# First three scans ahead of the second direction's sums, row copies on VectorE, GpSimd's first product held

### What does this kernel compute?

```python
u = _causal_conv_silu(x, conv_w, conv_b)
x_dbl = jnp.einsum('bdl,kd->bkl', u, xproj_w)
delta = jnp.einsum('dr,brl->bdl', dtproj_w, x_dbl[:, :r])
Bm = x_dbl[:, r:r + n]
Cm = x_dbl[:, r + n:]
delta = jax.nn.softplus(delta + dt_bias[None, :, None])
A = -jnp.exp(A_log)
dA = jnp.exp(jnp.einsum('bdl,dn->bdln', delta, A))
dBx = jnp.einsum('bdl,bnl,bdl->bdln', delta, Bm, u)
h = _ssm_scan(dA, dBx)
y = jnp.einsum('bdln,bnl->bdl', h, Cm)
y = y + Dp[None, :, None] * u
return y * jax.nn.silu(z)
```

### What does the change do?

VectorE copies the second direction's row tile from PSUM, which ScalarE did. VectorE does scans 0 to 2 ahead of the copy of the skip tile and the second direction's sums, and ScalarE does decays 0 to 2 ahead of that direction's exponentials, and decays 3 to 5 right behind them. The sums go by halves of 512 columns, with their rounded value in PSUM bank 3, so TensorE's first transposes into banks 3 and 4 wait until it is read. GpSimd's first product waits until VectorE has both halves of du; its second step no longer waits until the d of the second direction are read.

```diff
             def dbx_step(g, dr):
                 gp.wait_ge(b_in[g % RING], 16 * (g // RING + 1))
-                if g == 1:
-                    for h in range(NH):
-                        for th in range(2):
-                            wait_read(gp, f"d1{h}{th}")
                 for h in range(NH):
-                    gp.wait_ge(du_ok, NH * dr + h + 1)
+                    gp.wait_ge(du_ok, NH * dr + (NH if g == 0 else h + 1))
...
                 if k < DA_BANKS:
-                    sc.wait_ge(edge_ok, k + 1)
+                    sc.wait_ge(edge_ok, (1, 3, 2)[k])
...
-            silu_z(0)
-            silu_z(1)
-            copy_rows(1, 0)
-            silu_z(2)
-            silu_z(3)
-            copy_rows(1, 1)
+            for q in range(2 * NH):
+                silu_z(q)
             sc.preload_act_table(ACT.Exp)
+            sc.wait_ge(a_ok, 1)
+            for k in range(DA_BANKS):
+                decay(k)
             for h in range(NH):
                 exp_abs(1, h)
-            sc.wait_ge(a_ok, 1)
-            for k in range(DA_BANKS):
+            for k in range(DA_BANKS, 2 * DA_BANKS):
                 decay(k)
...
-                decay(4 * g + 3)
                 if g:
+                    decay(4 * g + 3)
                     for b in (6, 7):
                         weigh(g - 1, b)
-                if g < STEPS - 1:
+                if 0 < g < STEPS - 1:
                     decay(4 * g + 4)
-                if g == 0:
-                    decay(5)
...
                 if g == 0 and b < 4:
                     wait_read(pe, held_at_scan[HT_BANK + b // 2])
+                    pe.wait_ge(rest_ok, 3 * NH)
...
+            def add_max(dr, h, th):
+                _, rest = soft[dr][h]
+                ve.wait_ge(abs_ok, 2 * NH * dr + 2 * h + th + 1)
+                src = to_read(ve, f"d{dr}{h}{th}")
+                was_read(f"d{dr}{h}{th}", ve.scalar_tensor_tensor(rest[:, half(th)], src, 0.0, rest[:, half(th)],
+                                                                  ALU.max, ALU.add))
...
+            def add_rest_1(h):
+
+                e, rest = soft[1][h]
+                rounded = bank[:, HT_BANK, :]
+                ve.wait_ge(exp_abs_ok, NH + h + 1)
+                for th in range(2):
+                    link(ve.tensor_scalar(rounded, e[:, half(th)], 1.0, -1.0, ALU.add, ALU.add))
+                    ve.tensor_tensor(rest[:, half(th)], e[:, half(th)], rounded, ALU.subtract).then_inc(rest_ok, 1)
+                    ve.wait_ge(rest_ok, NH + 2 * h + th + 1)
+                    add_max(1, h, th)
+
+            def copy_rows_1(th):
+                src = to_read(ve, f"x1_{th}")
+                ve.wait_ge(one_rows_ok, 1)
+                was_read(f"x1_{th}", ve.tensor_scalar(rows[0:XM, 1, half(th)], src[0:XM, :], one_rows[0:XM, :], None,
+                                                      ALU.add))
...
-            for dr in range(2):
+            def take_c(dr):
                 evacuate(f"c{dr}", c_col[:, dr, :, :], lambda ap: tiles(ap[:, 0:B * QUAD], B)[:, :, C0 - QUAD:C0 - QUAD + N])
-            for k in range(DA_BANKS):
+
+            for th in range(2):
+                copy_rows_1(th)
+            take_c(0)
+            for k in (0, 2, 1):
+                if k == 1:
+                    take_c(1)
                 wait_read(ve, held_at_scan[k])
                 clear_edge(k, 0)
+            for k in range(DA_BANKS):
+                scan(k)
+            evacuate("skip", acc[:, :, :], lambda ap: tiles(ap, VB))
+            wait_read(ve, "skip")
             for h in range(NH):
-                add_rest(1, h)
-            evacuate("skip", acc[:, :, :], lambda ap: tiles(ap, VB))
+                add_rest_1(h)
...
-                    if g or i < 3:
+                    if g:
                         scan(k)
```

More of the change, by code:

```diff
@@ L1291, in clear_edge, with add_rest @@
                 ve.memset(tiles(bank[:, k, :], HB)[:, :, edge:edge + 1], 0.0).then_inc(edge_ok, 1)
-            def add_rest(dr, h):
-                e, rest = soft[dr][h]
-                ve.wait_ge(exp_abs_ok, NH * dr + h + 1)
+            def add_max(dr, h, th):
[4 more added lines that the diff above has]
+                                                                  ALU.max, ALU.add))
+            def add_rest(h):
+                e, rest = soft[0][h]
+                ve.wait_ge(exp_abs_ok, h + 1)
                 link(ve.tensor_scalar(rest, e, 1.0, -1.0, ALU.add, ALU.add))
                 ve.tensor_tensor(rest, e, rest, ALU.subtract).then_inc(rest_ok, 1)
-                ve.wait_ge(rest_ok, NH * dr + h + 1)
+                ve.wait_ge(rest_ok, h + 1)
                 for th in range(2):
[L1301 to L1304, removed]
+                    add_max(0, h, th)
+            def add_rest_1(h):
[12 more added lines that the diff above has]
+                                                      ALU.add))
             def add_log(h):
@@ L1346, in _ @@
             for h in range(NH):
-                add_rest(0, h)
+                add_rest(h)
             for h in range(NH):
```

### What does the profiler show before the change?

The page is one execution under the profiler, slowest core; times in us unless marked ns, Lnnn a source line. Parts: engine busy times, 40 slices in busy tenths (PEclk is TensorE's granted clock), DMA queues, the critical chain, the costliest instruction groups (busy, mean ns, idle before and its releaser), DMA issues.

```text
span 332.8 us, 5709 instructions
## 1 busy us (share of the span) xinstructions
PE 303.8 (91%) x1801; PEld 190.6 (57%) x1801; DVE 288.5 (87%) x495; ACT 254.5 (76%) x476; POOL 198.4 (60%) x134
## 2 busy tenths in 40 slices
PE   6999969899999999899999999999999999889980
PEld 5544446566555565455444554465665667588980
DVE  2787889999999999999999999987978998872573
ACT  2569999998999989899999999975777768422351
POOL 7600519999999999889898988441100000470254
PEclk9999979999999999999999999999999999979996
DMA  6996321131323233323233220000000000015010
GB/s 158 313 297 174 135 64 63 65 127 65 127 74 118 84 106 128 126 64 128 80 111 109 81 65 0 1 3 0 0 2 2 2 0 3 19 40 153 9 31 27
DMA packets 15362, 26.24 MB, mean 79 GB/s; under 512 B 1955, under 2 KB 8892, under 8 KB 15332
## 3 DMA queue, kind: packets, MB, share of 16 engines
q1 hardware_dynamic: 14564, 24.76, 23.9%
q0 software_dynamic: 768, 1.11, 1.1%
HBM read 23.49 MB, written 2.51 MB: 78 GB/s over the span
## 4 chain that ended last, share of the span: by engine, by line
PE 43%; DVE 23%; POOL 16%; issue 11%; ACT 3%; DMA 1%; POOLq 0%; SPq 0%; DVEq 0%; ACTq 0%
DVE arena L1331 18%; PE bank L781 17%; POOL arena L462 14%; PE bank L1027 5%; PE bank L825 4%; PE bank L1191 3%; PE bank L1199 3%; DVE acc L1341 2%; PE bank L1046 2%; PE bank L847 2%; PE bank L813 2%; PE bank L923 1%; DMA cw<-in_L_attn_convb_w 1%; PE bank L970 1%; POOL delta L444 1%
## 5 line engine op out<-in xcount | busy, mean ns | idle before, releaser
L462 POOL TENSOR_TENSOR arena<-arena,k_maskT 128x1024 f32<-128x1024 f32 x64 | 150.4, 2380 | 35.4 <-DVE arena L1318 19.7
L1331 DVE TENSOR_TENSOR_SCAN arena<-bank,arena 128x512 f32<-128x512 f32 x128 | 146.0, 1199 | 0.0
L781 PEld LDWEIGHTS bank<-ident,arena 128*128 128x128 f32 x718 | 77.7, 141 | 79.3 <-DVE arena L1331 52.0
L781 PE MATMUL bank<-ident,arena 128*128 128x128 f32 x718 | 103.9, 280 | 12.8 <-DVE arena L1331 7.8
L923 PE MATMUL bank<-conv_in_T,ident 128*128 128x512 f32 x192 | 93.4, 594 | 0.1
L569 ACT ACTIVATE bank<-delta,a_neg 128x508 f32<-128x508 f32 x128 | 88.1, 692 | 6.0 <-DVE arena L1331 5.2
L615 ACT ACTIVATE conv_in_T<-bank,c_col 128x256 f32<-128x256 f32 x192 | 80.4, 473 | 8.6 <-PE bank L781 7.7
L923 PEld LDWEIGHTS bank<-conv_in_T,ident 128*128 128x128 f32 x192 | 31.4, 191 | 15.9 <-issue 15.6
L474 POOL TENSOR_SCALAR rstd<-moments 128x2 f32<-128x2 f32 (+3 forms) x5 | 1.2, 249 | 59.6 <-DVE moments L1387 59.6
L1341 DVE SCALAR_TENSOR_TENSOR acc<-bank,c_col,acc 128x256 f32<-128x256 f32 x64 | 27.3, 467 | 0.5 <-PE bank L781 0.3
L683 ACT ACTIVATE arena<-bank 128x1024 f32<-128x1024 f32 x16 | 16.4, 1024 | 11.6 <-PE bank L781 11.6
(11 more groups left out here) (176 smaller groups left out, 322.4 us busy)
## 6 DMA issues: line engine op xcount, KB each, us to landing
k_maskT<-b_rows SPq DMA_DIRECT2D x32, 512.0 KB, 3.7
w_sb<-in_L_ffn_w SPq DMA_DIRECT2D x1, 2048.0 KB, 9.3
dispatched_tokens<-zeros SPq DMA_DIRECT2D x1, 650.0 KB, 18.1
x_tok<-in_x SPq DMA_DIRECT2D x1, 512.0 KB, 4.2
ctx_tok<-in_ctx SPq DMA_DIRECT2D x1, 512.0 KB, 4.3
out<-uT SPq DMA_DIRECT2D x1, 512.0 KB, 4.9
arena<-dispatched_tokens SPq DMA_DIRECT2D x1, 260.0 KB, 3.9
early_weights<-in_L_attn_in_proj_w SPq DMA_DIRECT2D x1, 256.0 KB, 5.0
```

The source lines that it names most:

```text
L462: gp.tensor_tensor(dBx[g % 2][h], du[:, dr, h, :], b_bc[:, g % RING, :], ALU.mult).then_inc(dBx_ok, 1)
L781: return pe.transpose(dst, src, ident[0:src.shape[0], 0:src.shape[0]])
L1331: ve.tensor_tensor_scan(o, a, v, 0.0, ALU.mult, ALU.add).then_inc(scanned, 1)
```

### How long did it take before?

| what | value |
|---|---|
| median of 3 runs | 335.93 us (334.76 to 336.08) |
| profiled execution, own time | 334.52 us |
| its span in the trace | 332.8 us |
| granted TensorE clock, mean | 0.98 |
| busy share TensorE / VectorE / ScalarE / GpSimd | 91% / 87% / 76% / 60% |
| VectorE's product du of the first half, second half | 1.22 us, 3.26 us |
| GpSimd's first product dBx, beside the second of these | 3.19 us |
| ScalarE's two row copies of the second direction | 0.69 us each |

### Did it help?

Change in run time: +0.78%.

The changed kernel takes 337.75 us (median of 6 runs, 336.69 to 338.89) against 335.41 us before (median of 6): the ratio is 1.0078, with a 95% interval from 1.0058 to 1.0097. That is slower by about 2.6 us by the ratio and 2.3 by the medians. Its profiled execution took 338.52 us, with a span of 336.7 us. The runs of both kernels lie in two groups (334.6 to 334.9 and 335.9 to 336.1 us before, 336.7 to 337.2 and 338.3 to 338.9 after), and the profiled execution before (334.52 us) is as fast as the lower group, that after is of the upper one.

What follows compares the result with a forecast made beforehand. VectorE was taken as the bound from the first scan on. Its own loss of about 0.7 us, some 0.8 us waiting for transposes and later waits put step 1 2.4 us later: 338.2 us, range 335.2 to 340.6.

Steps and rivals of the forecast that it cites:

- VectorE's own list: VectorE up to scan 3: 2.0 us saved, copies and longer sums added, scan 3 ending at 55.2 against 54.5, about 0.7 us lost.
- the twelve operations: Second direction's sums on VectorE: twelve operations of 512 columns, half with PSUM added, about 0.68 us each, some 8.2 us.
- The saved 2.0 us: Second product on VectorE: GpSimd's held product no longer stretches it from 1.22 to 3.26 us, which removes 2.0 us.
- The step that was mis-sized: TensorE behind the context: second bank free about 49.95, first transposes near 55.4 us, first weighted sums waiting some 0.8 us.
- Step 1 was forecast 2.4 us late: Scan step 1: stands 2.4 us later than before, as weighted sums wait for TensorE's transposes and filler.
- The forecast's 0.7 and 0.8 us: Ahead of step 1: VectorE alone loses about 0.7 us, and its first weighted sums wait some 0.8 us for TensorE.
- ScalarE's logarithms: ScalarE behind the context: its logarithms come late in the same way as TensorE, but within that lateness; no separate size.
- The way to the other side: Strongest faster case: rounding into PSUM about 0.4 us, TensorE's lateness hidden, about 1 us kept, 334.8 us; faster by over 0.5%: 0.12.

### Why the kernel got slower, point by point

**The main cause.** In the kernel before, VectorE does the 128 scans without a gap, so a delay ahead of them reaches the end. The change lets VectorE do three scans first and the second direction's sums after them. TensorE's turned (transposed) context needs two PSUM banks that those sums read, and the second came free at about 50.2 us in place of 46.3. Keys, twelve filler turns that only keep TensorE busy, and then the first transposes of the scans follow in TensorE's order. The transposes started at 56.18 us, not 52.34; VectorE's first weighted sums over the states waited 1.45 us for them, and its next ones 0.34 us. The last scan started 2.96 us later. With the context left out, and 32 fillers started earlier so that TensorE was at its high clock when the sums ended, both waits vanished and the last scan was only 0.82 us late; so 2.1 of the 2.96 us are waits for a late TensorE. The context alone accounts for 1.17 us of them. With it left out and the twelve fillers kept, these took 2.79 us at the low clock, and waits of 0.34 and 0.34 us stayed.

**VectorE's own list.** The forecast said that VectorE alone loses about 0.7 us: it saves 2.0 us on the stretched product, and pays for two copies and for sums of 8.2 us in place of 6.4. Measured: the product 1.23 us, the sums 8.2 us, scan 3 at its end at 55.4 us. With the context left out and the fillers moved, where no other engine was late, the last scan of step 1 (the second of the 32 steps) came 0.68 us late and the last of all 0.82. The forecast counted PSUM as added to half of the twelve operations; it was added to eight, and at 0.68 to 0.69 us each the sum did not change.

**The saved 2.0 us.** With the row copies and the held product alone the ratio was 1.0001: the sums started at 42.99 us as before. Some 1.6 us of the saving went into the two copies, and 0.5 into the wait for the second column tile, 1.53 us in place of 1.00. A shorter operation ahead of a wait shortens nothing.

**The step that was mis-sized.** The forecast had TensorE's transposes near 55.4 us and VectorE's first wait at 0.8 us, because it took the key products and the twelve fillers at their old 3.19 and 1.47 us. They took 3.62 and 1.82 us, the second bank came free 0.2 us later than forecast, and the wait was 1.45 us. TensorE now stood idle for 3.23 us ahead of the first context turns and for 0.99 us between the two groups of them, and its granted clock lay at the lower level (1.2 GHz) for longer. By stretches (us, busy time and count, granted clock, DMA share, GB/s), before and then after:

```profile
48.00:50.00 2.00, 2.00 (x3) 0.51 0.00 0
50.00:52.00 2.00, 1.97 (x14) 1.00 0.00 0
52.00:54.00 2.00, 1.66 (x15) 1.00 0.00 0
```

```profile
50.00:52.00 2.00, 1.79 (x6) 0.50 0.15 59
52.00:54.00 2.00, 2.00 (x4) 0.50 0.00 0
54.00:56.00 2.00, 2.00 (x12) 0.70 0.00 0
```

Step 1 was forecast 2.4 us late. Its last scan starts at 62.18 us where it started at 59.33, 2.85 us late. The forecast's 0.7 and 0.8 us leave some 0.9 for the next weighted sums, which waited only 0.34: one wait was forecast too short and the other too long. That the total of 338.2 us came as near to the measured 337.75 as it did is in part luck.

**ScalarE.** The forecast said that ScalarE's logarithms come late within TensorE's lateness. They do, but only just: without the twelve fillers TensorE was in time for the first weighted sums, VectorE at once waited 0.54 us for ScalarE's decay (and still 0.31 us for TensorE at the next sums), and the last scan gained 0.76 us, with a ratio of 1.0054.

**The way to the other side.** The forecast's strongest case for a faster kernel, 334.8 us, rested on TensorE's lateness being hidden, which it was not, and on rounding into PSUM at about 0.4 us for 512 columns. The operation took 0.69 us, as long as 1024 columns from SBUF to SBUF. The Trainium skill, "VectorE: DVE Perf Modes", section "Why PSUM operands drop a tier", says that an operand in PSUM keeps an fp32 operation out of the faster modes; the trace agrees, with 0.69 us for half the columns.

**Why the sums go over PSUM.** The old form, 1024 columns at a time with the rounded value in SBUF, is worse in the new place. With it the kernel took 340.34 us (ratio 1.0173): beside GpSimd's products the rounding took 2.06 us and the subtraction 3.25, against 0.68 and 1.22 once GpSimd waited, and the sums 9.8 us in all. The Trainium skill, "SBUF — State Buffer", section "Who interferes with whom", says that VectorE and GpSimd share a pair of SBUF ports: an operation of VectorE with two SBUF inputs contends there with a GpSimd instruction that reads SBUF, one in a two-port mode contends with GpSimd, and one with a single SBUF input, outside those modes, does not. Both forms agree: 0.69 us beside GpSimd with one operand in PSUM, 3.25 in place of 1.22 us with all in SBUF.

**What stays open.** In the two profiled executions 0.9 us of the difference lies behind the scans, where the work is the same. The traces do not tie it to the change: from the start of the last scan to the end the kernel before took 114.4 us and the changed one 115.3, but the changed one without the twelve fillers 114.5, and with only the context left out 114.4. With the context left out and the fillers moved it was again 115.3. In the two traces with 115.3 us the granted clock from 280 to 300 us was 0.85 and 0.83, in the six others 0.91 to 0.94; what lowers it there no run separates. With only the context left out the last scan came 1.17 us earlier but the median time stayed at 337.57 us, for which no run shows the reason. And no run kept the context and only raised the clock, so how much of the 2.1 us is the context's place and how much the low clock is not shown.

### What carries over to other kernels?

Before work is moved behind other work on one engine, list what it releases: here the sums freed two PSUM banks, and through them the context, the filler and the first transposes on TensorE, which cost more (2.1 us) than VectorE's own longer list (0.8). A wait that is filled on one engine is worth only what the next engine in the chain can follow. And where an engine will now idle ahead of a chain, price that chain at the clock it will find, not at the one it had.

### What did the runs show of the hardware?

TensorE's clock differed between executions with the same TensorE instructions up to there. With only the context left out, the products for the skip tile took 3.64 us from 41.27, at a granted clock of 0.50 from 42 to 44 us; with the fillers further behind moved, which changes nothing ahead of them, they took 2.05 us from 41.28, at 1.00. TensorE had stood idle for 0.28 us ahead of them in both. It cost nothing here, since VectorE read the tile only at 45.2 us. Later the twelve fillers took from 1.47 to 2.79 us by the clock that they found.
